# Output-weight folds and output projections placed between the last down projections, output weights in gate columns, layer-norm statistics issued ahead

### What does this kernel compute?

```python
xn = layernorm(x)
# attention in a latent space of 32 per head
q, k, v = split(xn @ c_attn_w.T + c_attn_b)          # to heads, 64 wide
q_lat, k_lat, v_lat = q @ q2l_w.T + q2l_b, k @ kv2l_w.T + kv2l_b, v @ kv2l_w.T + kv2l_b
q_lat, k_lat = rope(q_lat), rope(k_lat)
att = softmax(causal(((q_lat @ wqk_w.T + wqk_b) @ k_lat.T) * 32 ** -0.5))
y = (att @ v_lat) @ l2o_w.T + l2o_b                  # heads joined to 1024
s = y @ cproj_w.T + cproj_b
# gated feed-forward
h = silu(xn @ (w_gate / 127).T) * (xn @ (w_up / 127).T)
out = x + s * silu(h @ (w_down / 127).T)
```

### Which lines change?

Statistics and normalisation of a chunk of x, one plan entry "S" before, become two: "S" (statistics on VectorE) and "N" (root, scale, normalise). The statistics of chunk 1 come before the first ff, those of chunks 2 and 3 inside the first and second ff, normalisation of chunks 1 and 2 inside them and that of chunk 3 after the first table unit. Only chunk 0 is still normalised by both engines; the others by VectorE alone. In the last stage, CF and BO items stand between the D items of rows 5 and 6 instead of together after row 5; the D items (7, 2) and (7, 3) stand in the middle of the CP items of query chunks 0 and 1. The weights for CF and BO are no longer loaded to the ring but to columns of `xnT` where the gates of rows 6 and 7 are written later. The filler quota of a step goes from 7.0 and 5.6 matmuls (full and diagonal) to 7.3 and 5.9, and a CF or BO item at the head of the list before group 2, step j = 1, is now skipped instead of excluded by an assertion.

```diff
 EARLY_HT = 3
-FIRST = [("n", 0), ("t", 0), ("ff", 0), ("t", 1), ("ff", 1), ("w", 0), ("w", 1), ("w", 2), ("w", 3),
-         ("t", 2), ("q", 0), ("w", 4), ("q", 1), ("w", 5), ("ff", 2), ("w", 6), ("w", 7), ("t", 3),
+FIRST = [("s", 0), ("n", 0), ("t", 0), ("s", 1), ("ff", 0), ("t", 1), ("ff", 1), ("w", 0), ("w", 1), ("w", 2), ("w", 3),
+         ("t", 2), ("q", 0), ("n", 3), ("w", 4), ("q", 1), ("w", 5), ("ff", 2), ("w", 6), ("w", 7), ("t", 3),
          ("q", 2), ("w", 8), ("q", 3), ("w", 9), ("ff", 3), ("w", 10), ("q", 4), ("w", 11),
...
     late = []
-    for d in range(NCT):
+    for d in range(5):
         late += [("D", d, ch) for ch in range(4)]
-        if d == 5:
-            for g in range(4):
-                late += [("CF", g, 0), ("CF", g, 1), ("BO", g)]
+    cfs = {g: [("CF", g, 0), ("CF", g, 1), ("BO", g)] for g in range(4)}
+    late += [("D", 5, 0), cfs[0][0], ("D", 5, 1), cfs[0][1], ("D", 5, 2), cfs[0][2], cfs[1][0],
+             ("D", 5, 3), cfs[1][1], cfs[1][2], ("D", 6, 0)] + cfs[2]
+    late += [("D", 6, 1), ("D", 6, 2), ("D", 6, 3)] + cfs[3] + [("D", 7, 0), ("D", 7, 1)]
     for ch in range(4):
-        late += [("CP", d, ch) for d in range(NCT)]
+        late += [("CP", d, ch) for d in range(4)]
+        if ch < 2:
+            late += [("D", 7, ch + 2)]
+        late += [("CP", d, ch) for d in range(4, 8)]
     at = [0]
...
     for what, a in FIRST:
-        if what == "n":
+        if what == "s":
             plan.append(("S", a))
+        elif what == "n":
+            plan.append(("N", a))
         elif what == "t":
...
                     emit([(kind, ht, a)], 8)
-                if ht == 0 and a < 3:
-                    plan.append(("S", a + 1))
+                if ht == 0 and a < 2:
+                    plan.append(("N", a + 1))
+                elif ht == 1 and a < 2:
+                    plan.append(("S", a + 2))
         elif what == "w":
...
         plan.append(("X", n))
-        owed = min(owed + (7.0 if p < j else 5.6), 14.0)
+        owed = min(owed + (7.3 if p < j else 5.9), 14.0)
         if not late:
...
             continue
-        if q[0] in ("CF", "BO") and g < 2 or (g == 2 and j == 0):
-            assert q[0] == "D", q
+        if q[0] in ("CF", "BO") and (g < 2 or (g == 2 and j == 0)):
+            continue
         left = size[q[0]] - at[0]
...
         WEIGHTS += [("D", _it[1], c) for c in range(3)]
-    if _it[0] == "CF" and _it[2] == 0:
-        WEIGHTS += [("CF", _it[1], a) for a in range(2)]
 PROD_NO = {it[1:]: n for n, it in enumerate([it for it in ITEMS if it[0] == "U"])}
+D_NO = {it[1:]: n for n, it in enumerate([it for it in ITEMS if it[0] == "D"])}
 W_NO = {w: n for n, w in enumerate(WEIGHTS)}
-W_DONE = [ITEM_NO[("BO", w[1])] if w[0] == "CF" else ITEM_NO[(w[0], w[1], 3)] for w in WEIGHTS]
+W_DONE = [ITEM_NO[(w[0], w[1], 3)] for w in WEIGHTS]
+CF_AT = {0: (7, 1), 1: (6, 1), 2: (7, 2), 3: (7, 3)}
+LAST_U = max(k for k, it in enumerate(ITEMS) if it[0] in ("V", "G", "U"))
...
+        def cfw(g, a):
+            o = CF_AT[g][0] * T + a * 1024
+            return xnT[:, o:o + 1024]
...
         raw_in = [sem("raw_in%d" % b) for b in range(NRAW)]
+        cfw_in = {6: sem("cfw_in6"), 7: sem("cfw_in7")}
         w_in = [sem("w_in%d" % b) for b in range(NSLOT)]
...
-            eng.wait_ge(nrm_s if tt % 2 == 0 else nrm_v, tt // 2 + 1)
+            if tt in (0, 2):
+                eng.wait_ge(nrm_s, tt // 2 + 1)
+            else:
+                eng.wait_ge(nrm_v, tt // 2 + 1 if tt < 4 else tt - 1)
...
                     src = dram["wu"][w[1]]
-                elif w[0] == "D":
+                else:
                     src = dram["wd"][w[1]][:, w[2] * 1024:(w[2] + 1) * 1024]
-                else:
-                    src = dram["wcp"][2 * w[1] + w[2]]
                 po.dma_start(out=slot[n % NSLOT], in_=src).then_inc(w_in[n % NSLOT], 16)
+            def out_weight(g):
+                for a in range(2):
+                    po.dma_start(out=cfw(g, a), in_=dram["wcp"][2 * g + a]
+                                 ).then_inc(cfw_in[CF_AT[g][0]], 16)
...
                         nxt += 1
+                    if k == LAST_U:
+                        po.wait_ge(full[FB[k]], FU[k] + 1)
+                        po.wait_ge(full[FB[k - 1]], FU[k - 1] + 1)
+                        out_weight(0)
+                        out_weight(1)
+                    elif ITEMS[k][0] == "BO" and ITEMS[k][1] in (0, 2):
+                        po.wait_ge(full[FB[k]], FU[k] + 1)
+                        out_weight(2 if ITEMS[k][1] == 0 else 3)
                 if e[0] == "X":
...
                     for hh in range(a, b):
-                        w = W_NO[("CF", g, hh)]
                         if half == 0:
-                            pe.wait_ge(w_in[w % NSLOT], 16 * (w // NSLOT + 1))
+                            pe.wait_ge(cfw_in[CF_AT[g][0]], 32 * CF_AT[g][1])
                         ins = mm(ps[hh * 64:(hh + 1) * 64, :], cst("l2o"),
-                                 slot[w % NSLOT][:, half * 512:(half + 1) * 512])
+                                 cfw(g, hh)[:, half * 512:(half + 1) * 512])
                 elif kind == "BO":
...
                     for m in range(a, b):
-                        w = W_NO[("CF", it[1], m // 8)]
                         d = m % 8
-                        ins = mm(ps[:, 2 * d:2 * d + 2], slot[w % NSLOT][:, d * 128:(d + 1) * 128],
+                        ins = mm(ps[:, 2 * d:2 * d + 2], cfw(it[1], m // 8)[:, d * 128:(d + 1) * 128],
                                  lb[:], m == 0, m == 15)
...
+            def scale(c):
                 q = st4[:, 4 * c:4 * c + 4, :]
...
                 ve.wait_ge(scale_v, 2 * c + 2)
-                for tt in (4 * c + 1, 4 * c + 3):
+                for tt in (1, 3) if c == 0 else range(4 * c, 4 * c + 4):
                     s = st[:, tt * 16:(tt + 1) * 16]
...
-                n = 4 * d + ch
+                n = D_NO[(d, ch)]
                 k = ITEM_NO[("D", d, ch)]
...
-                n = 4 * d + ch
+                n = D_NO[(d, ch)]
                 s = gS[:, d * T + ch * 512: d * T + (ch + 1) * 512]
...
                     ve.wait_ge(full[FB[kd]], FU[kd] + 1)
-                    ve.wait_ge(gate_v, 28 + ch + 1)
+                    ve.wait_ge(gate_v, D_NO[(7, ch)] + 1)
                 ve.wait_ge(full[FB[k]], FU[k] + 1)
...
                     stats(e[1])
+                elif e[0] == "N":
+                    scale(e[1])
                 elif e[0] == "Q":
...
                               ).then_inc(root_s, 1)
-                sc.wait_ge(scale_v, 2 * c + 2)
-                for tt in (4 * c, 4 * c + 2):
-                    s = st[:, tt * 16:(tt + 1) * 16]
-                    if tt >= 4:
-                        k = ITEM_NO[("T", tt - 4)]
-                        sc.wait_ge(full[FB[k]], FU[k] + 1)
-                    sc.activation(xn[tt % 4], xst[tt % 8], AF.Identity, bias=s[:, 15:16],
-                                  scale=s[:, 14:15]).then_inc(nrm_s, 1)
+                if c == 0:
+                    sc.wait_ge(scale_v, 2)
+                    for tt in (0, 2):
+                        s = st[:, tt * 16:(tt + 1) * 16]
+                        sc.activation(xn[tt], xst[tt], AF.Identity, bias=s[:, 15:16],
+                                      scale=s[:, 14:15]).then_inc(nrm_s, 1)
...
             for e in PLAN:
-                if e[0] == "S":
+                if e[0] == "N":
                     normalise(e[1])
...
-                            sc.wait_ge(nrm_s, NT // 2)
-                            sc.wait_ge(nrm_v, NT // 2)
+                            sc.wait_ge(nrm_v, NT - 2)
                         sc.activation(vS[:, it[1] * 512:(it[1] + 1) * 512], ps, AF.Identity
```

### Where does the old version spend its time?

How to read it: one execution, slowest core, us unless ns; L and a number is a source line. 1 busy time by engine, 2 the same in 40 slices (tenths; PEclk the granted TensorE clock), 3 DMA queues, 4 the chain that set the end, 5 groups by cost and what they waited for, 6 DMA issues and landing times.

```text
span 1016.9 us, 22168 instructions; the slowest of 8 cores (1005.6 to 1016.9 us)
## 1 busy us (share of the span) xinstructions
PE 930.3 (91%) x8364; PEld 397.8 (39%) x8364; DVE 632.3 (62%) x888; ACT 464.7 (46%) x621; POOL 96.6 (9%) x173
## 2 busy tenths in 40 slices
PE   1767999999999999999999989999999999999885
PEld 1333444444444444433334334444444434444331
DVE  4435356588998999989999944225422631263568
ACT  1344333322222222222222257776767778667660
POOL 1000110000000000000000011012110212011010
PEclk9888999999999999999999979999999995999889
DMA  8942554001212222221222210110110114107425
GB/s 219 233 113 40 69 79 63 1 2 21 40 25 33 31 30 35 31 33 26 38 27 37 28 16 4 31 33 1 33 34 1 33 26 74 19 20 232 146 95 176
DMA packets 36375, 56.59 MB, mean 56 GB/s; under 512 B 3248, under 2 KB 19632, under 8 KB 36272
## 3 DMA queue, kind: packets, MB, share of 16 engines
q0 software_dynamic: 15120, 27.62, 18.9%
q1 hardware_dynamic: 21152, 27.55, 8.8%
HBM read 74.39 MB, written 8.39 MB: 81 GB/s over the span
## 4 chain that ended last, share of the span: by engine, by line
PE 79%; ACT 6%; DVE 6%; issue 5%; POOL 1%; DMA 1%; DVEq 0%; ACTq 0%; SPq 0%; POOLq 0%
PE PS L561 78%; ACT pT L1103 4%; POOL pT L554 1%; DVE hbuf L969 1%; DMA hbuf<-x 1%; DVE Dc L936 1%; PE PS L621 1%; DVE hbuf L820 1%; DVE Lc L924 1%; DVE hbuf L821 1%; DVE mp L900 0%; ACT hbuf L1064 0%; ACT L1130 0%; ACT L1056 0%; ACT pT L1130 0%
## 5 line engine op out<-in xcount | busy, mean ns | idle before, releaser
L561 PE MATMUL PS<-xnT,ring 128*128 128x512 bf16 x1536 | 366.6, 387 | 19.5 <-ACT pT L1130 17.4
L900 DVE TENSOR_REDUCE mp<-PS 128x2 f32<-128x1024 f32 (+3 forms) x320 | 326.0, 1061 | 46.1 <-PE PS L561 43.7
L1103 ACT ACTIVATE pT<-PS 128x1024 bf16<-128x1024 f32 (+1 forms) x288 | 264.4, 973 | 84.2 <-PE PS L561 83.2
L561 PEld LDWEIGHTS PS<-xnT,ring 128*128 128x128 bf16 x1536 | 142.3, 99 | 196.4 <-issue 56.2
L561 PE MATMUL PS<-hbuf,ring 128*128 128x512 bf16 x768 | 189.7, 387 | 0.4 <-DVE Dc L936 0.3
L1130 ACT ACTIVATE pT<-PS 128x512 bf16<-128x512 f32 x96 | 57.4, 598 | 150.2 <-PE PS L561 150.1
L1133 ACT ACTIVATE pT<-PS 128x512 bf16<-128x512 f32 x96 | 57.4, 598 | 140.0 <-PE PS L561 140.0
L561 PE MATMUL PS<-qT,kT 32*128 32x256 bf16 (+2 forms) x1280 | 93.7, 294 | 13.4 <-DVE hbuf L969 8.2
L561 PEld LDWEIGHTS PS<-hbuf,ring 128*128 128x128 bf16 x768 | 66.8, 99 | 89.8 <-issue 28.3
L916 DVE COPY Lc<-PS 128x256 f32<-128x256 f32 x32 | 13.6, 424 | 110.6 <-PE PS L561 110.5
L936 DVE COPY Dc<-PS 128x512 f32<-128x512 f32 x32 | 22.1, 692 | 92.4 <-PE PS L561 92.0
(11 more groups left out here) (73 smaller groups left out, 588.2 us busy)
## 6 DMA issues: line engine op xcount, KB each, us to landing
hbuf<-xT SPq DMA_DIRECT2D x32, 256.0 KB, 4.6
out<-hbuf SPq DMA_DIRECT2D x32, 256.0 KB, 2.3
ring<-wg POOLq DMA_DIRECT2D x24, 256.0 KB, 3.9
ring<-wu POOLq DMA_DIRECT2D x24, 256.0 KB, 4.5
hbuf<-wqkv POOLq DMA_DIRECT2D x24, 256.0 KB, 4.6
ring<-wd POOLq DMA_DIRECT2D x24, 256.0 KB, 5.1
hbuf<-x SPq DMA_DIRECT2D x8, 512.0 KB, 11.5
vS<-x SPq DMA_DIRECT2D x8, 512.0 KB, 17.4
```

Of the source, the lines that this page charges most:

```text
L561: return pe.matmul(out, lhsT, rhs, start=start, stop=stop, skip_group_check=True)
L900: ve.tensor_reduce(mp_buf(t, g)[:, 2 * hp:2 * hp + 2, c], pr[:, :, 0:N], AX.X, ALU.max).then_inc(m_v, 1)
L1103: sc.activation(pT[n % 2][:, hp * 1024:(hp + 1) * 1024].rearrange("p (h q) -> p h q", h=2)[:, :, 0:N], PS[:, b * 512:(b + 2) * 512].rearrange(
```

### What were the times without the change?

| | us |
|---|---|
| median of 3 runs | 1016.11 |
| lowest, highest | 1015.31, 1152.88 |
| the profiled execution, its time | 1018.4 |
| its span, slowest core (core 7) | 1016.9 |
| spans of the 8 cores | 1005.6 to 1016.9 |
| TensorE matmul busy | 930.3 (91%) |
| VectorE busy | 632.3 (62%) |
| ScalarE busy | 464.7 (46%) |

### What was expected?

The prediction took TensorE to bound the kernel. Its terms summed as 15 + 8 - 1 = 22 us off 1016; it took 995 us because other cores may gain less, range 984 to 1009.

### Did it help?

New time over old: 1.0098, so slower.

| | us |
|---|---|
| median before (5 runs) | 1016.36 |
| median of the changed kernel (5 runs) | 1027.6 |
| ratio, changed to before | 1.0098 (95% interval 1.0083 to 1.0113) |
| profiled execution of the changed kernel | 1025.28 |
| its spans by core | 1018.6 to 1023.7 |

The change made the kernel slower by 1%, some 10 us. Some executions of a kernel were disturbed (up to 1152.88 us before, 1073.01 us after) and still count in the medians, but not in the ratios, so differences between kernels are taken from the ratios here (0.1% is 1.0 us).

The account below looks back on a forecast made before the run.

Parts of the forecast that it names:

- 15 us off at the start: Start: early statistics and VectorE normalisation remove most of TensorE's 16.6 us of waits for a reader on ScalarE; 15 us off.
- 8 off at the folds: Folds, about 837 to 863 us at half clock: spreading them among down projections takes 8 us off, of at most 13.
- 1 on at the end: End: moved projections save 3 us, query-block stalls cost 3 to 5 back; net 0 to 2 us on, summed as 1.
- The second half of the step: Folds: down projections between them should keep TensorE fed; part of the 8 us off.
- The first half: Folds: at full clock TensorE's work there fits in half the time; part of the 8 us off.
- The end, 3 us off for the projections moved: End: about 8 of 16 output projections, one per 1.26 us, move into steps at about 0.9 us each; 3 us off.
- The stalls at the ends of query blocks, 3 to 5 us back: Query blocks ending among output projections: each costs a 2.43 us wait and half clock behind; three instead of two, 3 to 5 us back.

### Why was the prediction wrong?

The forecast was 995 us (984 to 1009), from 15 us off at the start, 8 off at the folds and 1 on at the end. The changed kernel took 1027.6 us against 1016.4.

**The main cause.** Spreading the short fold items between down projections made group 2 of the attention 18.0 us longer (94.5 to 112.5 us, of which 5 are work moved there). A step gets one item. Behind a step with a fold item alone (2 matmuls, or 16 tiny ones: a thin step) the plan pays the missing filler back as 14 matmuls in one step. In the thin steps TensorE idles, for exp on ScalarE and for the mask of GpSimd, and about where the 14 matmuls begin the granted clock falls from 1.00 to its half (1.2 GHz). Six such steps took 36.6 us on core 1 instead of 26.6. With the folds together again group 2 took 99.5 us (13.0 less, 4.1 of it work moved away) and the kernel 1017.5 us, 9.8 less by its ratio to the kernel before (1.0002, against 1.0098 for the change). With the fold matmuls merely doubled, which is 5.2 us more work, the six steps took 29.2 us and the kernel 1018.0 us, 8.3 less by the ratio (1.0016).

**The step that failed.** The forecast took 8 us off, of at most 13, for this: half clock lay over the folds before, at full clock TensorE's work there fits in half the time, and the down projections placed between the folds would keep TensorE fed. The second half of the step had the wrong sign. The down projections did not feed the fold steps: the plan issues at most one item a step, so a fold step stays as thin as it was wherever it stands, and there are still 12 of them. Spreading them turned a stretch of half clock over steps whose pace ScalarE sets into six falls over steps whose pace TensorE sets. The first half was too large. ScalarE, busy 9.3 of 10 us with exp and the folds' evictions, as the forecast itself says, left little room. In the kernel before with its fold matmuls doubled, the one core that kept full clock through group 2 took 92.9 us there. Before, the median core took 94.5 and core 7, the slowest, whose half clock reached into the 14 matmuls behind the folds, 97.5: so 1.6 and 4.6 us could be won (somewhat more without the added matmuls), not 8 to 13.

The Trainium skill, "TensorE: Matmul & The Clock Gate", section "HAM oscillation — how this bites in real kernels", describes the like for waits on DMA: bursts of matmuls with such waits between them fall to the low clock and pay the return to full clock again at each burst. This case agrees in kind, with waits of 0.60 and 0.85 us for exp and the mask in place of DMA: a batch of 14 took 4.76 us behind them, against 3.20 at full clock. By the penalty that this section of the Trainium skill states, half of the time spent at the low clock, the 26 us of the folds before (837 to 863 us) would cost 13 us, an estimate. On core 7, whose granted clock was 0.50 in all of them, the twelve fold steps took 29.1 us, and 26.1 at full clock with more matmuls in them: a cost of 2.9 us, and the measurement decides.

**The start, 15 us off: right in kind, twice too large.** The 16.6 us of waiting for the reader on ScalarE (16.5 on core 1) fell to 4.3 there, as forecast. The forecast also said that VectorE would wait for tiles of x, but put no price on it in its sum; TensorE then waited 10.1 us in one piece for VectorE, which stood at the statistics of chunk 2 until 49.2 us. Nor did half clock go away: the mean granted clock of the first 120 us on core 1 was 0.93 before and after. The start gained 6.3 us in the changed kernel; as the only change the early statistics made the start 7.2 us shorter and the kernel 7.4 us faster.

**The end, 3 us off for the projections moved: nothing.** 28 matmuls left the end and it became 6.0 us shorter, which is just the 6.0 us that they take elsewhere. The forecast compared 1.26 with 0.9 us a projection and missed that the projections of the third chunk had filled the wait for the last division, which is now idle time of 3.7 us.

**The stalls at the ends of query blocks, 3 to 5 us back: right in kind.** Three instead of two were forecast, and there are three. Group 3 took 2.9 us longer with 4.1 us less filler in it, so about 7 us were lost, more than the 3 to 5. With the division put behind the projection's first operation group 3 fell from 97.2 to 90.3 us and the kernel from 1027.6 to 1018.9 us, 7.1 less by the ratios. That run shortens all three stalls (a wait of 2.42 us to one of 1.29 at the last) and ends the half clock behind them, so it also acts on the two that were there before; how much the third stall alone costs is not shown.

**What stays open.** With the doubled fold matmuls and the later division the kernel takes 1013.4 us, by the ratios still 5.6 more than with the early statistics alone (5.8 on the median core). Its group 3 is 3.8 us shorter, but only by the filler moved away (4.1 us). Over the whole run the moved filler cancels out, and the doubled matmuls are 5.2 us of work, so they may be most of the rest; that was not tested. With the folds together again group 2 is still 5.0 us longer than before, with 0.9 us of work more; on core 1 the batch of 14 behind the folds has 2.2 of it (6.76 us against 4.56), and the rest was not followed. The waits for exp and the mask in thin steps beside diagonal ones (7.5 us more than before on core 1) are read from the trace and were not taken away by a run.

### What carries over to other kernels?

Half clock costs in full only where TensorE sets the pace: look at which engine is full in that very window before putting a price on it, and look at the step behind it too. When filler is handed out one item a step, short items make thin steps wherever they stand; keep them together, or fill them, and never let a debt be paid as one large batch right behind them. Before moving work away from an end, ask which wait it was filling. When a stage comes out as long as before, compare its steps: a gain and a loss of the same size can hide in it.

### What did the runs show of the hardware that was not expected?

Adding 24 matmuls of 512 columns whose results are the same made the changed kernel faster by 8.3 us (1027.6 to 1018.0 in the medians): the mean granted clock of group 2 on core 1 went from 0.88 to 0.95. The same program on eight cores with the same work also spread by 11.3 us between cores (1005.6 to 1016.9) in the kernel before, in part by where the clock fell on each: cores 4 and 7 took 3.0 us more in group 2 and 3.8 more in group 3 than the median core. With the same padding the spread of the profiled execution was 2.9 us (1006.9 to 1009.8).
